# Attention and coupling-network kernel: four PSUM banks for the row maxima, two for the scores, the network moved up by one bank

## The diff under test

The maximum units take banks 0 to 3 in turn instead of 0 to 2, and each waits for the unit four earlier. The scores take banks 4 and 5 in turn instead of 3 to 5, and each waits for the score two earlier. The network takes banks 4 to 7 instead of 3 to 6: its second chunk (c = 1) now lies in bank 6, that of the products with V, and in bank 7. Its wait for the copy out of bank 6 therefore stands one matmul group earlier (half 0 instead of half 1), and half 1 of the second chunk waits in the first cycle for the three small activations of the global network, which lie in bank 7. What next uses bank 7 after the network waits for the network's last activation.

```diff
--- before.py
+++ after.py
@@ -328,7 +328,7 @@
             return 2 * (NX * b + step) + pair + 1
 
         def s_bank(n):
-            return 3 + (n - 1) % 3
+            return 4 + (n - 1) % 2
 
         def out_at(b, step):
             return NC * (NG * b + step // NS) + STEPS[step % NS][0] + 1
@@ -647,17 +647,17 @@
                             .then_inc(g_act, 1)
                     act.wait_ge(f_mm, f_at(f, k, layer, c, half))
                     if layer == 1:
-                        a.activation(h1[:, c, half], ps[:, 3 + 2 * c + half, :], ACT.Gelu,
+                        a.activation(h1[:, c, half], ps[:, 4 + 2 * c + half, :], ACT.Gelu,
                                      bias=col[:, B1 + half:B1 + half + 1]).then_inc(f_act, 1)
                     elif layer == 2:
-                        a.activation(h2[:, c], ps[:, 3 + 2 * c, :], ACT.Gelu, bias=col[:, B2:B2 + 1])\
+                        a.activation(h2[:, c], ps[:, 4 + 2 * c, :], ACT.Gelu, bias=col[:, B2:B2 + 1])\
                             .then_inc(f_act, 1)
                     elif layer == 3:
-                        a.activation(h3[:, c, 0:HW], ps[:, 4 + 2 * c, 0:HW], ACT.Gelu,
+                        a.activation(h3[:, c, 0:HW], ps[:, 5 + 2 * c, 0:HW], ACT.Gelu,
                                      bias=col[:, B3:B3 + 1]).then_inc(f_act, 1)
                     else:
                         a.activation(gate[:, c].rearrange("p (q n) -> p q n", q=2),
-                                     ps[:, 3 + 2 * c:5 + 2 * c, 0:HW], ACT.Tanh, bias=half4[:, 0:1],
+                                     ps[:, 4 + 2 * c:6 + 2 * c, 0:HW], ACT.Tanh, bias=half4[:, 0:1],
                                      scale=0.5).then_inc(f_act, 1)
                         act.wait_ge(f_act, f_at(f, k, 4, c))
                         act.wait_ge(g_co, 4 * (f + 1))
@@ -721,7 +721,7 @@
                 i, c, w = UNITS[u]
                 off = CW + P - w if i // 4 == c else 0
                 dve.wait_ge(a_mm, n + 1)
-                bank = ps[:, n % 3, 0:w]
+                bank = ps[:, n % 4, 0:w]
                 v.tensor_tensor_reduce(out=bank, in0=bank, in1=mask[:, off:off + w], scale=1.0,
                                        scalar=NEG, op0=ALU.add, op1=ALU.max,
                                        accum_out=mx[:, g % 2, j, u:u + 1]).then_inc(a_free, 1)
@@ -838,7 +838,7 @@
             def bank7_free():
                 for name, value in bank7.items():
                     pe.wait_ge({"prep_ev": prep_ev, "m_cp": m_cp, "x2": x2, "t2_ev": t2_ev, "y_add": y_add,
-                                 "g_act": g_act}[name],
+                                 "f_act": f_act}[name],
                                value)
                 bank7.clear()
 
@@ -919,9 +919,9 @@
                 i, c, w = UNITS[u]
                 if n % AG == 0:
                     pe.wait_ge(stk[g], 16 * 2 * len(Q_PARTS) * (n // AB + 1))
-                if n >= 3:
-                    pe.wait_ge(a_free, n - 2)
-                mm(ps[:, n % 3, 0:w], QS[0:ROWS, g, j, i * P:(i + 1) * P],
+                if n >= 4:
+                    pe.wait_ge(a_free, n - 3)
+                mm(ps[:, n % 4, 0:w], QS[0:ROWS, g, j, i * P:(i + 1) * P],
                    KS[0:ROWS, g, j, c * CW:c * CW + w], True, True).then_inc(a_mm, 1)
 
             def scores(b, step, h):
@@ -933,8 +933,8 @@
                     pe.wait_ge(k_ones, 1)
                 if step == F_AT and h == 0 and live(b + PAST):
                     pe.wait_ge(f_act, f_at(b + PAST, CYCLES - 1, 4, NC - 1))
-                if n > 3:
-                    pe.wait_ge(s_free, n - 3)
+                if n > 2:
+                    pe.wait_ge(s_free, n - 2)
                 for j, w, off in blocks:
                     ins = mm(ps[:, s_bank(n), off:off + w], KS[:, g, h, j * P:(j + 1) * P],
                              QS[:, g, h, (c + 1) * CW - w:(c + 1) * CW], True, True)
@@ -1004,37 +1004,40 @@
                     if item == (0, 0, 4, 0):
                         pe.wait_ge(g_act, 3 * f + 2)
                         mm(ps[:, 7, 2:3], gw3_s[:], gh[0:F3, 1:2], True, True).then_inc(g_mm, 1)
-                        bank7["g_act"] = 3 * (f + 1)
                     if layer == 1:
                         if k == 0:
                             pe.wait_ge(t2_ev, 4 * f + 2 * (c + 1))
                             if live(b):
                                 pe.wait_ge(s_free, exp_at(b, F_AT - 1, HG - 1))
+                            if c == 1 and half == 0:
+                                pe.wait_ge(o_free, out_at(b, F_AT - 1) if live(b) else out_at(f, NX - 1))
                             if c == 1 and half == 1:
-                                pe.wait_ge(o_free, out_at(b, F_AT - 1) if live(b) else out_at(f, NX - 1))
+                                pe.wait_ge(g_act, 3 * (f + 1))
                         elif half == 0:
                             pe.wait_ge(f_up0, per_chunk(f, k - 1, c) + 1)
                         for t in range(KT):
                             if k > 0 and half == 0 and t == 1:
                                 pe.wait_ge(f_up1, per_chunk(f, k - 1, c) + 1)
-                            ins = mm(ps[:, 3 + 2 * c + half, :], w1_s[:, t, half * P:(half + 1) * P],
+                            ins = mm(ps[:, 4 + 2 * c + half, :], w1_s[:, t, half * P:(half + 1) * P],
                                      fT[:, t, sl], t == 0, t == KT - 1)
                     elif layer == 2:
                         for t in range(KT):
                             pe.wait_ge(f_act, f_at(f, k, 1, c, t))
-                            ins = mm(ps[:, 3 + 2 * c, :], w2_s[:, t, :], h1[:, c, t], t == 0, t == KT - 1)
+                            ins = mm(ps[:, 4 + 2 * c, :], w2_s[:, t, :], h1[:, c, t], t == 0, t == KT - 1)
                     elif layer == 3:
                         pe.wait_ge(f_act, f_at(f, k, 2, c))
                         for q in range(2):
-                            ins = mm(ps[F3 * q:F3 * (q + 1), 4 + 2 * c, 0:HW], w3_s[:],
+                            ins = mm(ps[F3 * q:F3 * (q + 1), 5 + 2 * c, 0:HW], w3_s[:],
                                      h2[:, c, q * HW:(q + 1) * HW], True, True)
                     else:
                         pe.wait_ge(f_act, f_at(f, k, 3, c))
                         for q in range(2):
                             rows = slice(F3 * q, F3 * (q + 1))
-                            ins = mm(ps[:, 3 + 2 * c + q, 0:HW], w4_s[rows, :], h3[rows, c, 0:HW], True, True)
+                            ins = mm(ps[:, 4 + 2 * c + q, 0:HW], w4_s[rows, :], h3[rows, c, 0:HW], True, True)
                     ins.then_inc(f_mm, 1)
                     units(units_ffn(b, item))
+                if live(f):
+                    bank7["f_act"] = f_at(f, CYCLES - 1, 4, NC - 1)
 
             pe.wait_ge(w_ld, 16 * 11)
             pe.wait_ge(consts, 9)
```

## The computation

```python
x = L0_attn_x                                # (8, 1024, 256) float32, 16 heads of 16
x = x + attention(layernorm(x))              # rotary embedding, causal softmax, projection Wo + bo
x = x + network(layernorm(x))

# attention, per head
att = einsum('bhqd,bhkd->bhqk', q, k) * scale
att = where(tril, att, -inf)
out = einsum('bhqk,bhkd->bhqd', softmax(att), v)

# network: a gate per token, applied in three cycles
gf = global_net(x.mean(axis=1, keepdims=True))
out = x
for _ in range(3):
    h = gelu(out @ w1 + b1)                  # 256 -> 256
    h = gelu(h @ w2 + b2)                    # 256 -> 128
    h = gelu(h @ w3 + b3)                    # 128 -> 64
    tf = sigmoid(h @ w4 + b4)                # 64 -> 1
    coupling = 0.1 + adaptive_range * (0.7 * gf + 0.3 * tf - 0.5) * 2.0
    out = out + coupling * twist(out)        # twist swaps the channel halves, with signs
```

## The kernel as it stood

| what | value |
|---|---|
| time, median of 3 runs | 1868.62 us (1867.41 to 1868.94) |
| the profiled execution: its own time | 1860.76 us |
| the profiled execution: span of the trace | 1859.0 us |
| TensorE (PE) busy | 1574.3 us, 85% |
| VectorE (DVE) busy | 1335.4 us, 72% |
| ScalarE (ACT) busy | 1034.4 us, 56% |
| GpSimd (POOL) busy | 580.9 us, 31% |
| chain that ended last, by engine | PE 46%, DVE 24%, DMA 10%, ACT 9% |

### Its profile

The page is one execution under the profiler, slowest core; times in us unless marked ns, Lnnn a source line. Parts: engine busy times, 40 slices in busy tenths (PEclk is TensorE's granted clock), DMA queues, the critical chain, the costliest instruction groups (busy, mean ns, idle before and its releaser), DMA issues.

```text
span 1859.0 us, 26289 instructions
## 1 busy us (share of the span) xinstructions
PE 1574.3 (85%) x8384; PEld 666.5 (36%) x8384; DVE 1335.4 (72%) x4116; ACT 1034.4 (56%) x2039; POOL 580.9 (31%) x830
## 2 busy tenths in 40 slices
PE   3479888898889888998889988998898988798866
PEld 1124324443234333443334333443334432243232
DVE  3488698777887788877877688877887677576123
ACT  1126656555656466655656466565766466465723
POOL 3534253401643035411544026410534016110300
PEclk9669989999999999999999999999999999899978
DMA  2715725342364135451363234551363222600300
GB/s 87 121 47 86 128 68 93 77 79 31 112 110 92 26 82 108 90 89 24 119 102 79 46 71 104 98 98 21 108 102 83 35 59 93 92 24 1 104 14 23
DMA packets 103035, 140.61 MB, mean 76 GB/s; under 512 B 14192, under 2 KB 66544, under 8 KB 102896
## 3 DMA queue, kind: packets, MB, share of 16 engines
q1 hardware_dynamic: 102896, 138.92, 37.4%
HBM read 87.23 MB, written 50.86 MB: 74 GB/s over the span
## 4 chain that ended last, share of the span: by engine, by line
PE 46%; DVE 24%; DMA 10%; ACT 9%; POOL 4%; issue 4%; SPq 2%; POOLq 0%; ACTq 0%; DVEq 0%
PE ps L836 45%; DVE ps L725 10%; DMA recip_dram<-den 4%; ACT prob L602 3%; DMA rec<-recip_dram 2%; DMA QS<-q_parts_dram 2%; ACT raw L664 2%; DVE rec L814 2%; DVE oT L819 1%; DVE rec L815 1%; DVE oT L817 1%; DVE mx L725 1%; ACT raw L659 1%; DVE stats L680 1%; DMA QS<-shp 1%
## 5 line engine op out<-in xcount | busy, mean ns | idle before, releaser
L725 DVE CUSTOM_DVE_ANT_0 ps<-ps,mask 128x512 f32<-128x512 f32 (+3 forms) x1536 | 821.1, 582 | 312.0 <-PE ps L836 308.4
L602 ACT ACTIVATE prob<-ps 128x512 f32<-128x512 f32 (+1 forms) x1280 | 644.6, 559 | 241.5 <-PE ps L836 237.2
L836 PE MATMUL ps<-KS,QS 96*128 96x512 bf16 (+3 forms) x1536 | 469.4, 345 | 119.0 <-DVE mx L725 92.8
L508 POOL TENSOR_SCALAR_AFFINE_SELECT prob<-prob 128x256 f32<-128x256 f32 (+1 forms) x384 | 193.2, 506 | 991.4 <-ACT prob L602 991.0
L836 PE MATMUL ps<-QS,KS 99*128 99x512 bf16 (+3 forms) x1536 | 437.3, 339 | 68.0 <-ACT prob L602 37.8
L836 PE MATMUL ps<-prob,V 128*32 128x512 f32 (+3 forms) x3072 | 325.1, 511 | 31.6 <-ACT osb L594 20.5
L836 PEld LDWEIGHTS ps<-KS,QS 96*128 96x128 bf16 x1536 | 144.8, 100 | 511.9 <-DVE mx L725 315.8
L836 PEld LDWEIGHTS ps<-QS,KS 99*128 99x128 bf16 x1536 | 143.9, 100 | 256.1 <-ACT prob L602 144.2
L725 DVE DVE_READ_ACCUMULATOR2_ANT mx<- 128x1 f32 x1536 | 215.8, 140 | 0.2
L836 PE MATMUL ps<-oT,w_s 128*128 128x512 f32 x384 | 190.5, 619 | 0.0
L836 PE MATMUL ps<-prob,w_s 64*128 64x256 f32 (+2 forms) x576 | 158.1, 475 | 8.5 <-ACT prob L656 4.6
(11 more groups left out here) (83 smaller groups left out, 1421.9 us busy)
## 6 DMA issues: line engine op xcount, KB each, us to landing
KS<-k_parts_dram SPq DMA_DIRECT2D x192, 128.0 KB, 6.8
QS<-q_parts_dram SPq DMA_DIRECT2D x192, 128.0 KB, 7.3
q_parts_dram<-parts SPq DMA_DIRECT2D x32, 384.0 KB, 3.2
k_parts_dram<-parts SPq DMA_DIRECT2D x32, 384.0 KB, 2.9
heads_dram<-osb SPq DMA_DIRECT2D x24, 512.0 KB, 3.5
xn<-in_x SPq DMA_DIRECT2D x8, 1024.0 KB, 8.5
res<-in_x SPq DMA_DIRECT2D x8, 1024.0 KB, 6.9
out_y<-res SPq DMA_DIRECT2D x8, 1024.0 KB, 7.4
```

The source lines that it names most:

```text
L508: g.affine_select(out=block_in, in_=block_in, compare_op=ALU.is_ge, fill=0.0, base=0, pattern=[[0, 2], [0, n], [1, P]], channel_multiplier ...
L602: a.activation(prob[:, buffer(b, step, pair), h % 2, 0:w], ps[:, s_bank(n), 0:w], ACT.Exp, scale=float(D) ** -0.5).then_inc(s_free, 1)
L725: v.tensor_tensor_reduce(out=bank, in0=bank, in1=mask[:, off:off + w], scale=1.0, scalar=NEG, op0=ALU.add, op1=ALU.max, accum_out=mx[:, g ...
L836: return t_.matmul(dst, lhsT, rhs, start=first, stop=last)
```

## Measured

Run time went up by 0.94%.

| kernel | median | range | runs |
|---|---|---|---|
| before | 1868.01 us | 1865.85 to 1868.94 | 4 |
| with the change | 1884.62 us | 1878.83 to 1886.31 | 4 |

The ratio is 1.0094, 95% interval [1.0068, 1.0121]: 0.9% slower. The profiled execution with the change took 1886.31 us. TensorE's granted clock does not explain the loss: over the profiled execution it was 0.95 of full speed with the change and 0.94 before.

What follows compares the result with a forecast made beforehand. No one engine was taken to bound the kernel; TensorE's fixed order holds up VectorE and ScalarE. Gaining 30 to 45 us from the maxima bank and losing 15 to 30 us for scores gave about 14 us gained: 1854 us, range 1828 to 1890.

Steps and rivals of the forecast that it cites:

- What bounds the kernel: Where the change acts, no one engine: TensorE's fixed order makes a matmul waiting for its bank hold up VectorE and ScalarE.
- The gain of the fourth maxima bank: Units start one VectorE unit earlier, 0.58 us; a third to half of TensorE's 92.8 us waiting for VectorE, 30 to 45 us.
- The 0.84 us wait: A TensorE wait around which VectorE runs without a gap, so an extra bank only makes TensorE wait later.
- The loss of the third score bank: Scores wait for the exponential one place later, 0.56 us; 33 us on 59 waits, counted as 15 to 30 us lost.
- a ScalarE held up by GpSimd: Source of new score waits: ScalarE idles 2.43 us for GpSimd, then TensorE 2.26 us for ScalarE.
- Part of this lies where ScalarE sets the pace anyway: Part of the score bank's loss falls where ScalarE sets the pace; the loss was counted as 15 to 30 us.
- The network: The wait for global activations delays one matmul group per batch, ScalarE still having two gate activations; counted as nothing.
- The way to the other side: Two score banks too few: exponential waits grow over 50 us, units give back only 25 us, about 1890 us; slower 0.33.

## Looking back

### Why the prediction was wrong

The prediction forecast 1854 us, a gain of 0.8%; the kernel took 1884.62 us, 0.9% more. The main cause is the lost third score bank: with two score banks, three maxima banks and the network moved the kernel took 1923.57 us, 3.2% above the kernel with the network alone moved (ratio to the kernel before 0.9998). The fourth maxima bank gives back 2.1% of that, and the difference is the loss.

- **What bounds the kernel: right.** It said that TensorE, with its one fixed order, holds up both VectorE and ScalarE whenever a matmul waits for its bank. After the change TensorE's wait for exponentials is 120.9 us (37.8 us before) and its wait for VectorE 31.4 us (92.8 us before); VectorE idles 338.3 us ahead of the units instead of 312.0 us, though the units have more banks. With the third score bank taken and the units' banks left at three, VectorE's wait for their matmuls rose from 305.6 to 371.4 us, which fits units held up behind waiting scores.
- **The gain of the fourth maxima bank: right in size, partly by luck.** The prediction put it at 30 to 45 us, a third to a half of TensorE's 92.8 us of waiting for VectorE. Beside two score banks it measured 41 us (ratio 1.0094 against 1.0316); beside three it was not measured. TensorE's wait for VectorE fell by 40.6 us with it (72.0 to 31.4 us), but it had fallen by 20.5 us with the loss of the score bank already, and 13 of the 41 us are in the networks, which the prediction did not name: they take 56.9 us each instead of 58.8 us; with three maxima banks they take 58.8 us wherever the network lies. The 0.84 us wait in which it saw VectorE busy without a gap was the weight load's; TensorE's matmuls ran on meanwhile.
- **The loss of the third score bank: wrong, and the step that failed.** The prediction put it at 15 to 30 us: the 59 waits that were there, each longer by one exponential of 0.56 us, less what ScalarE hides, with new waits only where ScalarE is held up. It measured 59 us. Waits that were there are not the waits that come: there were 269 after, most of them where those of before were short.
- **Where they came.** The second score of a tick went from 5.6 to 60.3 us of waiting. It now needs the fourth exponential of the tick before, ahead of which ScalarE copies out bank 7 (the bank of projections and transposes). With that copy moved behind the fourth exponential and nothing else changed, the time falls from 1.0094 to 0.9956 of the kernel before, while the same move in the kernel with three score banks gives 0.9954. So the move is worth 1.4% with two banks and 0.5% with three, and the 0.9% between is as large as the net loss of the change. The prediction had named a ScalarE held up by GpSimd as the source of new waits, and missed ScalarE's own other work. (The 2.26 us that it read there as TensorE's wait is the weight load's; the matmul waited 1.92 us.)
- **"Part of this lies where ScalarE sets the pace anyway": wrong.** There the second bank is too few as well. In the last batch's ticks 20 to 39, where no units are left, the change took 56.5 us instead of 48.4 us. Once round a tick, from its third score over the next tick's second score and the products with V to the next third score, TensorE needs 2.89 us instead of 2.40 us: the second score waits for the fourth exponential and no longer for the third, which is 0.49 us earlier, and the products and the third score stand behind it. With the products with V halved the difference between the kernels in five such ticks was still 1.9 us of 2.2, at a granted clock of 1.00 in all of them. That is shown in these ticks only; how much of the 59 us is this, and how much ScalarE's other work, was not taken apart further.
- **The network: right.** Its move was counted as nothing, and alone it gave 0.9998 [0.9976, 1.002] of the time before.
- **The way to the other side** came in the main: the prediction said that with two score banks the wait for exponentials could grow by more than 50 us, at 1890 us in all; it grew by 83 us. It gave as the reason that two banks no longer span the products with V or a held-up ScalarE, and only 25 us for the units; these gave 41 us, and in the five ticks the length of the products was not what counted.

The Trainium skill, Perfetto Trace Analysis, section Matmuls, advises letting independent matmul groups rotate through several PSUM banks, so that ScalarE's or VectorE's emptying of one overlaps the matmuls of the next; its section Optimization Strategy reads the same gap, repeated on an engine that ought to be saturated, as a possible sign of too few buffers. The traces agree with both: a third score bank is worth 3.2% and a fourth maxima bank 2.1%, and ScalarE's gap ahead of a tick's third exponential, which repeats, comes to 2.96 us in five ticks with two score banks against 1.19 us with three.

### What to carry to other kernels

Before a bank is taken from a queue, follow its round trip in the trace (producer's start to consumer's start, consumer's start to the next producer's start) and compare it, divided by the banks that would be left, with the interval at which the consumer starts, not with its duration: here 1.08 / 2 = 0.54 us against 0.49 us. That shows that two banks are too few, but in the ticks without units it accounts for only half of what a tick is longer by. For the price, follow the producer once round its program with the waits that would be there: the second score waited for one exponential more, and the products and the third score behind it came 0.49 us later in each tick. Then read the consumer's own program between the two operations that the shorter queue ties together; whatever stands there, here a copy of 0.6 us out of another bank, can now stop the producer and all that it feeds. Waits counted in the trace of the longer queue don't tell of those that the shorter one makes. A change of order in the consumer's program may cost nothing: here it took 1.4% off with two banks.

### Unexpected of the hardware

- Exponentials of 128x512 that last 0.60 us start 0.49 us apart when their inputs are ready (four in 2.06 us).
- With the products with V halved and two score banks the granted clock of the last batch's ticks 20 to 39 was 0.61; it was 0.92 with the products whole. It ran at 1.00 in ticks 23 to 27, with TensorE busy for 10.63 of 13.10 us, and then fell; from 1728 to 1738 us it stood at 0.50, the lower of the two levels (1.2 GHz), with TensorE busy for 9.21 of 10 us, as this window shows:

```profile
1728.00:1738.00 10.00, 9.21 (x51) 2.40 (x50) 1.23 (x1) 6.15 (x13) 4.99 (x8) 0.50 0.79 189
```

The stretch took 61.3 us with less work, 56.5 us with all of it. The other halved kernel had 0.85 there and took 48.6 us, 48.4 us uncut.
